# Router, constants and fallback units rearranged in a gated cross-attention and mixture-of-experts kernel on one core

## What was changed

The router's logits are accumulated by TensorE in the same bank as the attention output, from a transposed copy of x that is loaded beside the context and from router columns with their mean taken off; the separate router product, its copy on ScalarE and the add on VectorE go. The exponential of the routing softmax becomes a sigmoid on ScalarE with three more operations on VectorE (`s / (1 - s)`). The gate's sum goes to VectorE. Six small constants come in one transfer, and the bias `bv` comes already repeated to 128 rows. Context buffers are 4, of 224 more columns, not 5, and come free when the output is done. Groups are 6, 6, 6, 6 and 8 sequences. Expert 1's weights are split in the expert stage. The first two fallback blocks are one unit each and overlap with the units on both sides; the third holds the rest.

```diff
-CX = 3 * H + 2 * C + 2
+CX = 3 * H + 2 * C + 2 + 2 * S
-XS, CS, HR = 8, 5, 16
-GROUPS = ((0, 8), (8, 8), (16, 8), (24, 6), (30, 2))
+XS, CS, HR = 8, 4, 18
+GROUPS = ((0, 6), (6, 6), (12, 6), (18, 6), (24, 8))
...
         @block.sync
-                if b >= 1 and b + 4 < B:
-                    sp.wait_ge(s["av_ps"], b)
-                    load_cx(b + 4)
+                if b >= 1 and b + 3 < B:
+                    sp.wait_ge(s["o_ps"], b)
+                    load_cx(b + 3)
...
         @block.gpsimd
-            def sum_z(b):
...
-            def exponential(j):
...
-                gp.tensor_tensor(ex[...], euler[...], expo[...], ALU.pow).then_inc(s["ex_ok"], 1)
...
+            scatter_rows(LATE)
+            power2(30)
+            for t in range(LATE + 1, B):
                 scatter_rows(t)
...
         @block.scalar
-            act_e.dma_start(wk_sb[:], ...)   # and wq, bq, bk, gates, bvc, wr
+            act_e.dma_start(small_sb[:], small).then_inc(s["proj_in"], 16)
             act_e.dma_start(wvn_sb[:], ...)
             act_e.dma_start(wv_sb[:, :, 0:H], ...)
-                act_e.dma_start(bv_sb[:, 0:H], bv.rearrange("(o a) -> o a", o=1).to_broadcast([KC, H]))
+            act_e.dma_start(bv_sb[:, 0:H], bv).then_inc(s["const_in"], 16)
...
-            def take_router(t):
...
+            def exponential(j):
+                sc.activation(sg[:, 0:g, :], expo[:, 0:g, :], ACT.Sigmoid).then_inc(s["ex_ok"], 1)
...
-                if 8 <= b < 14:
-                    split_hi(0, b - 8)
-                if 17 <= b < 23:
-                    split_hi(1, b - 17)
+                for kind, i in SPLIT_AT.get(b, ()):
+                    split_fallback_hi(i) if kind == "F" else split_hi(0, i)
+            normal2(28)
+            normal2(29)
+            for t in range(LATE, GROUPS[INNER][0]):
+                make_base(t)
+            normal2(30)
+            normal2(31)
+            exponential(INNER)
...
         @block.vector
+            def sum_z(b):
+                dve.wait_ge(s["z_ok"], b + 1)
+                until(dve, s["o_ps"], b - 1)
+                own.link(v.tensor_tensor(zs[:, b % 2, :], z_sb[:, b % 2, 0, :], z_sb[:, b % 2, 1, :], ALU.add))
+                v.tensor_tensor(zs[:, b % 2, :], zs[:, b % 2, :], z_sb[:, b % 2, 2, :], ALU.add).then_inc(s["zs_ok"], 1)
...
             for b in range(B):     # order in an iteration
+                if b >= 1: add_x(b - 1); stats2(b - 1)
+                sum_z(b)
+                lower_av(b)
+                # then norms, PART_AT, splits
-            part_B(3)
             add_x(31)
             stats2(31)
             args2(30)
...
+            for part in ("A", "N", "B", "C", "D"):
+                parts[part](INNER)
...
         @block.tensor
             def output(b):
...
+                for h in range(2):
+                    mm(ps_o[0:S, H:HX], xT_of(b)[:, h, :], wrc[:, h, :], False, False)
                 pe.wait_ge(s["zs_ok"], b + 1)
...
-            def router_y(t):
...
+            def unit(u, cut, k, before_q, fallbacks=None, fallback=None):
                 gate_up(q, 0)
                 if before_q is not None:
                     down(u, before_q, 3)
+                if fallback is not None:
+                    down_fallback(fallback + 1, u)
...
+                elif k + 1 < len(FBLOCKS):
+                    pe.wait_ge(s["f_split"], 5)
+                    pe.wait_ge(s["gT_ok"], pe.snap(lo + k + 1))
+                    gate_up_fallback()
+                    down(lo, FBLOCKS[k] % 2, 3)
+                    next_hT(pe.snap(lo + k + 1))
+                    cut = k + 1
-                    for i in range(2):
-                        pe.wait_ge(yo_ok[i], lo)
-                    with pe.Fori(cut, end) as f:
-                        unit_fallback(f, lo)
...
-                    for i in range(2):
-                        pe.wait_ge(fyo_ok[i], cut1)
```

More of the change, by code:

```diff
@@ L39, with group_of, raw_of, raw_count @@
 LN_EPS, RMS_EPS = 1e-5, 1e-6
[L42 to L48, removed]
+INNER = len(GROUPS) - 1
+LAST = [b0 + g - 1 for b0, g in GROUPS]
+PART_AT = {LAST[j] + 4 + i: (p, j) for j in range(INNER) for i, p in enumerate(("A", "N", "B", "C", "D"))}
+RANK1_AT = {LAST[j] + 6: j for j in range(INNER)}
+RANK2_AT = {LAST[j] + 7: j for j in range(INNER)}
+EXP_AT = {LAST[j] + 6: j for j in range(INNER)}
+ROWS_AT = {LAST[j] + 9 + i: (GROUPS[j][0] + i,) for j in range(INNER - 1) for i in range(GROUPS[j][1])}
+LATE = GROUPS[INNER - 1][0]
+SPLIT_AT = {4: (("F", 0), ("F", 1)), 5: (("F", 2), ("F", 3)), 6: (("F", 4), ("E", 0)), 7: (("E", 1), ("E", 2)),
+            8: (("E", 3), ("E", 4)), 14: (("E", 5),)}
+def group_of(t):
+    return [j for j, (b0, g) in enumerate(GROUPS) if b0 <= t < b0 + g][0]
+def raw_of(e):
+    return 0 if e == 0 else (e + 1) % 2
+def raw_count(e):
+    return 64 * (1 + len([k for k in range(e) if raw_of(k) == raw_of(e)]))
 class Chain:
@@ L253, in no_previous, with single_before @@
             return e == 0 or (e - 1) in FBLOCKS
-        def f_before(e):
-            return sum(1 for b in FBLOCKS if b < e)
+        def single_before(e):
+            return FBLOCKS.index(e - 1) if e - 1 in FBLOCKS[:-1] else None
         block = stack.enter_context(nc.Block())
@@ L373, in _ @@
                 else:
-                    end = sp.value_load(fend_i[0:1, k:k + 1], min_val=k + 1, max_val=N // UNIT)
                     units_before = cumulated(FBLOCKS[k] + 1)
                     sp.wait_ge(tail_in[E], 16)
[L377 to L382, removed]
+                    if k + 1 < len(FBLOCKS):
+                        load_unit(sp.snap(units_before + k), FBASE + k * UNIT)
+                        cut = k + 1
+                    else:
+                        end = sp.value_load(fend_i[0:1, 0:1], min_val=k + 1, max_val=N // UNIT)
+                        with sp.Fori(k, end) as f:
+                            load_unit(sp.snap(f + units_before), sp.snap(f * UNIT + FBASE))
+                        cut = end
+            units = cumulated(E)
+            load_unit(sp.snap(units + cut), FBASE)
             for p in range(2):
@@ L385, in _ @@
             sp.wait_ge(s["fill_out"], 16)
+            for i in range(2):
+                all_added, all_fadded = sp.snap(units * 16), sp.snap(cut * 16)
+                sp.wait_ge(added[i], all_added)
+                settle(sp, s["settled"])
+                sp.wait_ge(fadded[i], all_fadded)
+                settle(sp, s["settled"])
         @block.gpsimd
@@ L705, in _ @@
                 else:
-                    end = act_e.value_load(fend_i[0:1, k:k + 1], min_val=k + 1, max_val=N // UNIT)
-                    with act_e.Fori(cut, end) as f:
-                        unit_fallback(f, lo)
-                    cut = end
+                    if k + 1 < len(FBLOCKS):
+                        unit_fallback(k, lo)
+                        cut = k + 1
+                    else:
+                        end = act_e.value_load(fend_i[0:1, 0:1], min_val=k + 1, max_val=N // UNIT)
+                        with act_e.Fori(k, end) as f:
+                            unit_fallback(f, lo)
+                        cut = end
         @block.vector
@@ L927, in _ @@
                         args2(b - 2)
+                sum_z(b)
+                lower_av(b)
+                if b == 0:
+                    dve.wait_ge(s["wv_hi"], 1)
+                    v.tensor_tensor(wv_split[:, 1], wv_sb[:], wv_split[:, 0].bitcast(F32), ALU.subtract).then_inc(s["wv_ok"], 1)
+                    dve.wait_ge(s["c_gp"], 1)
+                    own.put(v.tensor_copy(before_r[:], before[:]))
+                    own.put(v.tensor_copy(ones_r[:], ones[0:S, :]))
+                    own.put(v.tensor_copy(dumpn[:], dump_i[:]))
+                    own.link(v.tensor_copy(rev8[:], iota8_i[:]))
+                    own.link(v.tensor_scalar(rev8[:], rev8[:], -1.0, float(E), ALU.mult, ALU.add))
+                    stats1(4)
+                if b >= 3 and b % 2 == 1:
+                    scales2(b - 3)
                 if b % 2 == 1 and b + 3 < B:
                     scales1(b + 3)
-                if 4 <= b < 9:
-                    split_fallback_lo(b - 4)
-                if 8 <= b < 14:
-                    split_lo(0, b - 8)
-                if 17 <= b < 23:
-                    split_lo(1, b - 17)
-                lower_av(b)
+                if b + 5 < B:
+                    stats1(b + 5)
+                    if b % 2 == 0:
+                        args1(b + 4)
+                if b in PART_AT:
+                    part, j = PART_AT[b]
+                    parts[part](j)
+                for kind, i in SPLIT_AT.get(b, ()):
+                    split_fallback_lo(i) if kind == "F" else split_lo(0, i)
                 own.restart()
-            part_B(3)
             add_x(31)
@@ L1010, in unit @@
                         weigh(prev, dve.snap(u - 1), cut)
+                    if f == 0 and fallback is not None:
```

(34 more changed lines are left out.)

471 lines of the change are left out of this document (188 added, 283 removed).

## The computation

```python
def attention(q, k, v, Wq, bq, Wk, bk, Wv, bv):        # Wq, Wk: 64 x 256
    qp, kp, vp = q @ Wq.T + bq, k @ Wk.T + bk, v @ Wv.T + bv
    z = sigmoid(qp @ kp.T / 8)
    return z @ vp

def ffn(x):                                            # 3584 tokens
    probs = softmax(x @ Wr)                            # 8 experts
    w_topk, e_topk = top_k(probs, 2)
    pos = rank of each (token, choice) in its expert;  keep = pos < 1024
    h = rms(buf[e]) * norm_w[e]                        # 1024 rows an expert
    exp_out = (gelu(h @ Wg[e]) * (h @ Wu[e])) @ Wd[e] + buf[e]
    combined = x + sum(w_topk * exp_out * keep)
    fh = rms(x) * f_norm
    fout = (gelu(fh @ fWg) * (fh @ fWu)) @ fWd + x
    return where(any choice not kept, fout, combined)

x = x + tanh(g_xattn) * attention(layernorm(x), ctx, ctx)
x = x + tanh(g_ffn) * ffn(layernorm(x))
```

## Where the time went without the edit

| what | value |
|---|---|
| time, median of 3 | 565.69 us |
| the profiled execution's own time | 562.7 us |
| its span in the profile | 561.0 us |
| TensorE busy / VectorE / ScalarE / GpSimd | 437.9 / 293.8 / 250.0 / 265.9 us |
| TensorE busy, 14 to 28 us | 5.61 of 14 us |
| VectorE, ScalarE, GpSimd busy, 100 to 140 us | 28.72, 27.66, 27.39 of 40 us |
| transfers, 100 to 140 us | 235 GB/s, 0.70 of the DMA engines' time |
| TensorE busy, 220 to 275 us | 5.70 of 55 us |
| TensorE busy, 400 to 450 us | 44.99 of 50 us, mean granted clock 0.90 |

### One profiled run, no edit

One profiled execution on the slowest core, in us unless ns is written; L12 is line 12 of the kernel. 1 busy time (PEld: TensorE's weight loads), 2 busy tenths in 40 slices (PEclk: granted clock), 3 DMA queues, 4 the chain that ended last, 5 costly groups with the idle time before them and its releaser, 6 DMA issues.

```text
span 561.0 us, 10820 instructions
## 1 busy us (share of the span) xinstructions
PE 437.9 (78%) x3364; PEld 404.0 (72%) x3364; DVE 293.8 (52%) x973; ACT 250.0 (45%) x594; POOL 265.9 (47%) x300
## 2 busy tenths in 40 slices
PE   2499989898789985000599769999969999699990
PEld 1478877786668764000599669999959999699990
DVE  2134577867477547312155636557537485465550
ACT  2066666677467635110134415445416463254330
POOL 3024237577967977886023322434442443524342
PEclk9999999999899967555599968999969999989995
DMA  7458454587489224235175632734645625424341
GB/s 256 167 161 276 158 179 129 185 311 210 138 261 305 88 70 150 62 113 183 40 216 115 171 59 40 199 71 77 194 76 118 151 46 113 66 52 56 61 77 19
DMA packets 41790, 75.95 MB, mean 135 GB/s; under 512 B 7045, under 2 KB 27266, under 8 KB 41602
## 3 DMA queue, kind: packets, MB, share of 16 engines
q1 hardware_dynamic: 28256, 59.15, 32.4%
q0 software_dynamic: 11424, 15.41, 16.1%
q10 hardware_dynamic: 2066, 0.86, 0.6%
HBM read 56.07 MB, written 24.35 MB: 143 GB/s over the span
## 4 chain that ended last, share of the span: by engine, by line
PE 55%; POOL 12%; issue 11%; DMA 9%; DVE 5%; ACT 3%; ACTq 1%; DVEq 1%; SPq 1%; POOLq 1%
PE bank L1060 52%; POOL payload L437 5%; POOL ex L428 4%; DMA out<-yo,sidx_now 4%; DMA bv_sb<-bv 3%; PE bank L1181 2%; DMA hg<-payload 1%; PE bank L1072 1%; DVE yo L993 1%; POOL zs L422 1%; POOL out L487 1%; POOL rs L416 1%; DMA payload<-hrow,slot_i 0%; DVE avT L754 0%; POOL zs L423 0%
## 5 line engine op out<-in xcount | busy, mean ns | idle before, releaser
L1060 PE MATMUL bank<-hgT,wg_sb 128*128 128x256 f32 x624 | 94.5, 289 | 8.2 <-DVE yo_fb L1035 4.3
L1060 PE MATMUL bank<-hgT,wu_sb 128*128 128x256 f32 x624 | 92.5, 286 | 0.0
L487 POOL DMA_INDIRECT out<-yo,sidx_now x52 | 81.4, 1565 | 22.5 <-POOL sidx_now L481 13.5
L1060 PEld LDWEIGHTS bank<-hgT,wg_sb 128*128 128x128 f32 x624 | 84.5, 198 | 9.5 <-issue 9.3
L1060 PE MATMUL bank<-wd_sb,act 128*128 128x256 f32 x624 | 85.3, 287 | 0.0
L1060 PEld LDWEIGHTS bank<-hgT,wu_sb 128*128 128x128 f32 x624 | 83.1, 195 | 0.0
L674 ACT ACTIVATE gel<-bank 128x256 f32<-128x256 f32 x104 | 39.9, 384 | 94.7 <-PE bank L1060 89.7
L1060 PEld LDWEIGHTS bank<-wd_sb,act 128*128 128x128 f32 x624 | 78.6, 193 | 0.2 <-DVE act L1005 0.2
L1001 DVE TENSOR_TENSOR bank<-gel,bank 128x256 f32<-128x256 f32 x104 | 44.4, 427 | 60.2 <-ACT gel L674 54.9
L437 POOL DMA_INDIRECT payload<-hrow,slot_i x64 | 61.2, 956 | 18.7 <-issue 17.2
L481 POOL COPY sidx_now<-ring 128x2 int32 x26 | 4.8, 185 | 136.5 <-DVE yo L993 136.5
(11 more groups left out here) (178 smaller groups left out, 736.1 us busy)
## 6 DMA issues: line engine op xcount, KB each, us to landing
cx_sb<-cx SPq DMA_DIRECT2D x32, 760.0 KB, 4.8
hg<-payload SPq DMA_DIRECT2D x31, 272.0 KB, 3.1
payload<-pad SPq DMA_DIRECT2D x9, 544.0 KB, 4.9
x_sb<-x SPq DMA_DIRECT2D x32, 112.0 KB, 4.7
out<-base SPq DMA_DIRECT2D x32, 112.0 KB
raw_g<-wg SPq DMA_DIRECT2D x5, 512.0 KB
raw_u<-wu SPq DMA_DIRECT2D x5, 512.0 KB
raw_d<-wd SPq DMA_DIRECT2D x5, 512.0 KB
```

The lines of the kernel that those rows point to most:

```text
L487: gp.indirect_dma_start(out=out, out_offset=bass.IndirectOffsetOnAxis(ap=idx[:, i:i + 1], axis=0), in_=src[:, i, :], in_offset=None, compu ...
L1060: return t_e.matmul(o, l, r, start=first, stop=last)
```

## On the chip

The kernel now needs 9.5% less time.

| what | before | after |
|---|---|---|
| time, median of 4 runs | 565.7 us (564.9 to 567.46) | 512.19 us (510.95 to 513.47) |
| ratio after / before, 95% interval | | 0.905 (0.902 to 0.9081) |
| the profiled execution's own time | 562.7 us | 512.14 us |
| its span, mean granted clock | 561.0 us, 0.895 | 510.4 us, 0.929 |
| first gate, second gate, last gate | 28.8, 33.5, 211.6 us | 13.7, 19.8, 184.0 us |

The two spans differ by 50.6 us, and the marks of the table cut this into stretches: 13.7 us until the second gate, 13.9 us in the loop from there to the last, 4.0 us from the last gate to the last landed row, 19.2 us from the first expert matmul to the end, and -0.2 us between these.

A forecast was written before the change was run, and what follows sets the result against it. Four stretches in sequence were taken to set the end: start, attention loop (TensorE the limit in undisturbed iterations), row scatters, fallback borders. Gains of 12 + 4 + 0 + 22 = 38 us off 565.7 gave 528 us, between 513 and 544.

The forecast's parts named there:

- Loop: Attention loop: 31 iterations at TensorE's 5.2 us need 162 us, but the last gate comes after 179; gain of 4 us.
- The power that the forecast pointed at: Attention loop, GpSimd: an exponential of 10.5 us holds back the gate's sum behind it; both leave GpSimd.
- VectorE's fuller routing parts: Attention loop: VectorE gets the sum and more routing work per iteration and will hold TensorE up in some iterations.
- Start: Before the loop: one packed transfer and a bias without broadcast end the wait for constants; loop starts 12 us earlier.
- Scatters: Behind the loop: fourteen rows remain; exponentials' time saved on GpSimd is mostly lost waiting for the eight-sequence last group; gain 0.
- Fallback: Borders at the fallback blocks: overlap gains 13 us at the second, 8 at the first, 1 at the last; 22 together.
- The feared way to a slower kernel: Loop: four larger, later-freed context buffers make every iteration wait some 1.4 us for its load; about 570 us, slower 0.03.

## Review

### Why the prediction was right in its direction and short in its sum

The prediction was 528 us, a gain of 38 us out of four terms: 12 at the start, 4 in the attention loop, 0 in the scatters behind it and 22 at the fallback blocks. 53.5 us were measured. By the profiled executions the same terms are 13.7, 13.9, 4.0 and 19.2 us, so most of what was missing is the loop's.

There is no single cause of the whole gain. The largest is the fallback units' overlap with the units on both sides: with that alone undone in the changed kernel, the time rose by 16.0 us. Undone alone in the same way, the place of the weight pieces (the steps in which ScalarE and VectorE split an expert's weights into a high and a low part), within an iteration of VectorE and among the iterations, is worth 15.8 us (9 to 17 by the range of its four runs; 13.6 us of it between the loop's gates, where the pieces had cost 9.1 us before the change). The packed constants, with the bias that comes repeated, are worth 9.1 us, and the gate's sum and the exponentials leaving GpSimd 5.2 us, and only together. That these add up was not tried. The router's move into the output's bank and the groups of six were not undone by themselves.

**Loop: the step that failed.** "I count a gain of 4 us" was the loop's term; between the second gate (the write of the attention gate `z_sb` in the second iteration) and the last the profile has 13.9 us. The loss that could be won back was put too low to begin with: the forecast set 31 iterations of 5.2 us against 179 us, which leaves 17 us, but only 30 intervals were left behind its mark, and over 30 of 5.12 us the excess was 24.5 us. What this excess was made of, and what became of it:

- The diff also changes the order within a VectorE iteration, which the forecast did not price: the copy of the attention result that TensorE needs for its output now comes ahead of the weight pieces; the routing parts stay where they were, between this copy and the next iteration's residual. Before, a piece of 0.75 us, itself waiting for ScalarE's half, stood in front of it, and iterations with a piece took mostly 5.9 us in place of 5.12, 9.1 us in all. With one piece in each of twelve iterations again, in front of that copy, these twelve took 12.4 us more than in the changed kernel, and the kernel 528.03 us. With the same pieces behind that copy they took 0.7 us more; that kernel took 521.08 us, most of it from a wait of SyncE for a weight buffer that only it had. So it is their place within the iteration that gained, rather than that some left the loop, which is all that the forecast named.
- The waits for GpSimd cost more than TensorE's idle time, and these too were left inside the 4 us. Before, the gate's sum stood behind a power of 10.54 us and a pair of scatters, and TensorE idled 3.89 us for it; but the interval between two gates was 7.4 us too long, since the granted clock was 0.50 (1.2 of 1.2 and 2.4 GHz) over the 7 us behind the wait, and the bias matmuls took 1.22 us instead of 0.61. In another interval a wait of 2.33 us, again with slow matmuls behind it, and one of 0.91 us at a weight piece came to 6.0 us. The power that the forecast pointed at had no scatters behind it and cost about 0.4 us. The changed kernel has no such interval, its longest is 6.70 us. With the sum and the powers back on GpSimd, but in groups of six, two such intervals took 7.52 and 6.93 us, not 11.10 and 12.50: a power takes 8.02 us there, so the smaller groups probably took a part of these waits away, which no run isolates.
- VectorE's fuller routing parts were expected to hold TensorE up, and they do: five intervals are 6.36 to 6.39 us. They cost 6 us in all (five times 1.2), less than what the change took away.

The gate's sum's move from GpSimd to VectorE is worth nothing by itself: with the sum alone back on GpSimd the kernel took 510.57 us, with the four exponentials alone back there 513.51 us, with both 517.41 us. The sum was a problem only because a power of 8 to 10.5 us could stand in front of it; either cure was enough. How much of the 5.2 us lies in the loop is not shown, since in the profiled execution of that kernel the second gate came 5.2 us later, and between the other kernels with the same start it moves by 4.6 us. On the Trainium skill's page "GPSIMD Engine Reference", section 3.1 "Elementwise — side-by-side cycle accounting", VectorE comes out about twice as fast for an addition with two inputs of 2,048 elements. The trace has 424 ns on GpSimd and 276 ns on VectorE for one of the sum's 125x112 operations, a factor of 1.5 at this smaller size, and this difference didn't decide anything here.

**Start: right, 12 us forecast, 13.7 measured at the second gate.** The size has some luck in it: in the eight profiled kernels with the packed constants the second gate comes 8.5 to 13.7 us earlier than before, and the changed kernel's own execution is the earliest. The bias and the small constants left the chain of waits as forecast. With the ten transfers put back, the second gate came at 30.4 us in place of 19.8, and the kernel took 521.27 us: 9.1 us of the gain come from the packing and the repeated bias together. Where TensorE waits for the constants does not matter any more: with the packed constants awaited ahead of the first scores, as before, the kernel took 511.94 us, the same. On transfers the Trainium skill says, on the page "DMA: Bandwidth & Descriptors" under "Rules for kernel authors", "Coalesce into one large transfer" where there are many small ones. The trace agrees: one transfer of 204 KB landed 3.1 us after its issue, while the last of the seven that it replaces, 8 KB, took 11.17 us.

**Scatters: 0 forecast, 4.0 us measured.** The forecast was that the time saved on GpSimd would be lost in a wait for the last, larger group. The wait is there, 6.19 us, with another of 5.55 us ahead of it, together 11.7 us. Before, exponentials of 8.07 and 2.95 us stood in the same stretch, 11.0 us. So that step was right: by these alone nothing would have come of it. The 4.0 us can be counted out of the two timelines, though no run isolates them: the forecast took fourteen rows to be left behind the loop in both, but behind the last gate GpSimd had 32 scatters (16 rows) to do before and 30 after, which makes 2.5 us at 1.25 us each, and it started the first of them 0.2 us behind that gate in place of 1.8.

**Fallback: 22 us forecast, 19.2 measured, and put in the wrong places.** The forecast gave the second block 13 us, the first 8, the last 1, because the second stood in an 18-us gap between full work and the last one still closed itself. The trace has 5.8 us at the second, 7.2 at the first and 5.3 at the last, and 2.4 us at the end of the program, which stayed when the blocks were closed again and whose cause is open. The gap at the second block held work (14 of 19 us of TensorE were busy): the chain of waits leaves TensorE at 401.4 us, but TensorE worked on until 409.6. From the transposes ahead of it to those behind it passed 20.24 us, only 11.4 more than an ordinary unit's 8.86, and 5.8 of these went. At the last block TensorE no longer waits on either side, neither for the unit's results nor for the block's own (1.0 us in the block's middle is left), and it gained as much as the others. With the blocks closed again the kernel took 528.14 us, and every border lost 5.5 to 6.4 us.

**The feared way to a slower kernel** was that contexts in four buffers would make every iteration wait 1.4 us for its load. It did not occur: the undisturbed iteration is 5.16 us, and the context's load lands 5.1 us after its issue, against 4.8 before, though transfers now move 256 GB/s between 100 and 180 us instead of 233.

### What to carry to other kernels

Read a diff for the order that it leaves on each engine, not only for the operations it moves: what TensorE reads next should stand ahead of work that nobody waits for, and here undoing that order cost more than putting the work back on GpSimd. Price a wait of TensorE by the distance between two marks across it, such as two gates, and not by the idle time alone. A border where an engine drains on purpose can give back at most what the distance across it exceeds an ordinary unit's, here about half of that, and not the length of the gap in the chain of waits, which has work in it.

### What the runs showed of the hardware that was not expected

A power on GpSimd is priced by its columns: 112x64 took 10.54 us, 112x48 took 8.02 us, so 2.5 us for 16 more columns. Of seven constants issued in a row, the first, of 64 KB, landed after 2.7 us, and the third, of 0.5 KB, after 5.7 us. After waits of 2.33 and 3.89 us in full work TensorE's granted clock fell (mean 0.72 over the 6 us behind the first, 0.50 over the 7 us behind the second); the intervals that hold them were 6.0 and 7.4 us too long. With the sum and the exponentials back on GpSimd it fell even behind waits of 0.62 and 0.89 us that stood close together (mean 0.60 over the 4.3 us behind them), while in the kernel before it stayed at 1.00 behind one of 1.81 us. A wait of SyncE for one weight buffer held the next context's load, which needs no weights, until the piece was split: that interval of the loop took 11.12 us. At the start of the profiled executions four key matmuls took 1.52 us at a granted clock of 1.00, where they take 0.85 us later on at the same reading. Between kernels with the same start, the first context landing later (up to 2.5 us) and these slow matmuls going on for longer moved the second gate by up to 5 us.
